# Two matmuls on idle operands behind each expert tile's up product

## The chip, the cores and the metric

The kernel runs on one core of one Trainium2 chip. The metric is device time in microseconds (us) of one execution. Times before are those of three runs of the kernel, and of one more execution that the profiler recorded.

## What is computed

A macaron layer over 4 x 256 = 1024 tokens of width 256: a feed-forward block with a mixture of experts, an attention block, and the same feed-forward block again.

```python
x = L0_attn_x
x = x + 0.5 * _L0_ffn_ref(_layernorm(x, axis=-1), ...)
x = x + _L0_attn_ref(_layernorm(x, axis=-1), ...)       # 16 heads of 128, causal
x = x + 0.5 * _L0_ffn_ref(_layernorm(x, axis=-1), ...)

# _L0_ffn_ref: a shared expert of width 704, and 8 experts of width 176, two per token
gu = x @ shared_gate_up_w.T
g, u = jnp.split(gu, 2, axis=-1)
shared = jax.nn.silu(g) * u @ shared_down_w.T
...
gu_e = jnp.einsum('th,eih->tei', x, w1)
ge, ue = jnp.split(gu_e, 2, axis=-1)
he = jax.nn.silu(ge) * ue
ye = jnp.einsum('tei,ehi->teh', he, w2)
out = jnp.einsum('teh,te->th', ye, combine.astype(x.dtype)) + shared
```

## The kernel before

The program has three stages: the first feed-forward block (called f0 here), the attention, and the second feed-forward block (f1). Every engine works through its own list in program order, and the engines meet at semaphores.

**Precision.** Each fp32 operand is kept as a high part and a low part, and a product is three matmuls into one bank: high by high, high by low, low by high. `split_matmuls` (L183 to L185) issues the three; `stacked_matmuls` (L189, L190) issues two, where both parts lie in one operand.

**The expert loop.** The router sorts the token-expert pairs into NM = 23 tiles of 128 rows, each of one expert. `run_pe` of a feed-forward stage works on three tiles at a time. Its `step(m, b)` is, on TensorE:

- `tile_in(m + 1)`: two transposes (L1132) of the gathered tile into a bank of `pair_x`; ScalarE (`tile_high`, L626) and VectorE (`tile_low`, L852) then make its high and low parts.
- `up(m)`: two times three matmuls of 352 columns. ScalarE takes the silu (L678) and VectorE multiplies (L931).
- `inner_turn(m - 1)`: two transposes (L1180, L1181) of the product of the tile before, into bank 5 - b. ScalarE (L674) and VectorE (L924, L926) make the parts.
- `down(m - 2)`: five matmuls of 256 columns (L183 to L185, L189, L190). ScalarE's `tile_out` (L685) copies the result into a ring `ye` of YR = 6 buffers.

Steps 3 to 21, 19 in each feed-forward stage, are issued by `step`. The first tiles and the last one are written out apart. Each step is unrolled in the program.

**GpSimd's queue.** `gather(m)` (L566) fetches the rows of tile m with an indirect DMA, up to XR = 10 tiles ahead, and `scatter(m)` (L572) writes the rows of tile m back to memory, OUT_LAG = 12 places behind the gathers: twelve gathers, then gather and scatter by turns, then the last twelve scatters. `tile_out(m)` waits until scatter m - 6 has landed, since it fills the same buffer.

**After the loop.** TensorE does the rest of the shared expert (`shared_up`, `second_down`). In f0 it then issues 22 matmuls on idle operands (`keep_warm`, `WARM[2]`) and the transposes of the next norm (`norm_turn`, L241), which wait for the normalised rows from VectorE (`norm_apply`, L233). VectorE, in its order: the last `shared_mul` and `shared_low`, then the adds of the scattered rows (`add`, L967), which wait for SyncE to load them back (L535) once the last scatter has landed. f1 ends with these adds and the output DMAs.

The rows of the trace name `keep_warm`'s matmul L196; its operand is `rank_w`.

Of the kernel before, what the change touches and what calls it, by code (L numbers as in the profile page):

```python
# [38 lines left out]
WARM = (24, 4, 22)  # L39
OUT_LAG = 12  # L40
XR = 10
YR = 6
NST = 4
NIN = 8
# [59 lines left out]
def macaron(nc, x_in, consts, wgate, wgu, wd, w1, w2, wqkv, wo, bqkv, bo, out):  # L104
    ctx = ExitStack()
    with ctx:
        def sbuf(name, shape, dt=FP32, stack=ctx):
            return stack.enter_context(nc.sbuf_tensor(name, shape, dt))

        def sem(name):  # L110
            return ctx.enter_context(nc.semaphore(name))
# [35 lines left out]
        y_before = [0] * NT  # L147
        s_xe = [sem(f"s_xe{b}") for b in range(XR)]
        s_yst = [sem(f"s_yst{b}") for b in range(YR)]
        s_in = [sem(f"s_in{b}") for b in range(NIN)]  # L150
# [7 lines left out]
        area = sbuf("area", [P, NST * STW])  # L158
        assert QKV + (XR + YR - NT - 2) * D <= NST * STW and QKV + 2 * TOK + 2 * D <= 2 * NE * D
        w_raw, wo_raw = area[:, 0:QKV], area[:, QKV:QKV + 2 * D]  # L160
# [19 lines left out]
        def split_matmuls(pe, psum, lhs, rhs, first, last):  # L180


            pe.matmul(psum, lhs[0], rhs[0], start=first, stop=False)  # L183
            pe.matmul(psum, lhs[0], rhs[1], start=False, stop=False)  # L184
            return pe.matmul(psum, lhs[1], rhs[0], start=False, stop=last)  # L185
# [6 lines left out]
        def keep_warm(pe, b, count):  # L192


            for _ in range(count):
                pe.matmul(bank[b][:, 0:2 * P], rank_w[:, 0, :], rank_w[:, :, :].rearrange("p a b -> p (a b)"),  # L196
                          start=True, stop=True)
# [70 lines left out]
        def ffn(tag, first, n, after):  # L268
# [7 lines left out]
            with loc:  # L276
                def sb(name, shape, dt=FP32):
                    return sbuf(f"{name}_{tag}", shape, dt, loc)
# [11 lines left out]
                lgT = [rows[:, a, :] for a in range(4)]  # L290
                spare = [area[:, QKV + (2 + b) * D:QKV + (3 + b) * D] for b in range(XR + YR - NT - len(lgT))]
                xe = [xn[:, b, :] for b in range(NT)] + spare[:XR - NT]
                ye = lgT + spare[XR - NT:]
                assert len(xe) == XR and len(ye) == YR
                xeT_h = [sb(f"xeT_h{b}", [P, KD * P], FP32R) for b in range(2)]
# [84 lines left out]
                def ring_uses(m, depth):  # L380

                    return (0 if first else -(-(NM - m % depth) // depth)) + m // depth
# [67 lines left out]
                def up_bank(m):  # L450

                    return bank[4 + m if m < 2 else pair_up + m % 2]
# [42 lines left out]
                def run_sp(sp):  # L495
# [35 lines left out]

                    for b in range(YR):
                        sp.wait_ge(s_yst[b], 16 * ring_uses(b + (NM - 1 - b) // YR * YR, YR) + 16)
                    for j in range(NT):
# [467 lines left out]
                def run_pe(pe):  # L1002
# [125 lines left out]
                    def tile_in(r, b):  # L1128

                        pe.wait_ge(s_xe[r % XR], 16 * (ring_uses(r, XR) + 1))  # L1130
                        for k in range(KD):
                            last = pe.transpose(bank[pair_x + b][:, k * P:(k + 1) * P],  # L1132
                                                xe[r % XR][:, k * P:(k + 1) * P], ident)
                        last.then_inc(s_tx, 1)
# [24 lines left out]
                    def expert(reg):  # L1159
                        return pe.snap(reg, min_val=0, max_val=NE - 1)  # L1160
# [6 lines left out]
                    def up(m, b):  # L1167
                        e = expert(e_up)
                        pe.wait_ge(s_txh, m + 1)
                        pe.wait_ge(s_txl, m + 1)  # L1170
                        for k in range(KD):
                            part = slice(k * P, (k + 1) * P)
                            last = split_matmuls(pe, up_bank(m)[:, 0:2 * IM],
                                                 (xeT_h[b][:, part], xeT_l[b][:, part]),
                                                 (w1_h[:, e, k, :], w1_l[:, e, k, :]), k == 0, k == KD - 1)
                        last.then_inc(s_eu, 1)

                    def inner_turn(m, b):
                        pe.wait_ge(s_em, m + 1)
                        pe.transpose(bank[4 + b][:, 0:P], he[b][:, 0:P], ident)  # L1180
                        pe.transpose(bank[4 + b][:, P:2 * P],  # L1181
                                     he[b][:, IM - P:IM], ident).then_inc(s_th, 1)

                    def down(m, b, guard=True, more=True):
                        e = expert(e_down)
                        pe.wait_ge(s_thh, m + 1)
                        pe.wait_ge(s_thl, 2 * (m + 1))
                        if guard:

                            pe.wait_ge(s_ye, m - 1)  # L1190
                        y = bank[6 + b][:, 0:D]
                        split_matmuls(pe, y, (heT_h[b][0:I1, 0:P], heT_l[b][:, :]),
                                      (w2_h[0:I1, e, 0, :], w2_l[0:I1, e, 0, :]), True, False)
                        if more:
                            next_experts(m + 3)
                        stacked_matmuls(pe, y, heT_h[b][:, P:2 * P],
                                        w2_h[:, e, 1, :], w2_l[:, e, 1, :]).then_inc(s_ed, 1)

                    def step(m, b, guard=True):

                        tile_in(m + 1, 1 - b)
                        up(m, b)
                        inner_turn(m - 1, 1 - b)
                        down(m - 2, b, guard)

# [27 lines left out]
                    down(0, 0, False)  # L1233
                    pe.wait_ge(s_hl, latest + 1)
                    step(3, 1, False)
                    for m in range(4, NM - 1):
                        step(m, m % 2)
# [628 lines left out]
```

## Time and profile before

| what | value |
|---|---|
| median of 3 runs | 522.7 us (522.5 to 522.79) |
| the profiled execution, its own time | 521.75 us |
| its span, first to last instruction | 519.9 us |
| mean granted TensorE clock | 0.997 of full |
| PE busy | 504.0 us, 97% of the span, 3337 matmuls |
| DVE, ACT, POOL busy | 348.1, 276.3, 277.6 us |

The profiled execution took 0.95 us less than the median of the runs. What lies outside its span (1.85 us) is start and end of the program. Matmuls are pipelined, so a matmul's duration is its latency. What one adds to a stream of them is the distance between two of them, which is read from the starts, or from the pieces of the chain that ended last.

### The profile page before, as it was taken

Reading aid. Unit: us, or ns where it says so; the run is one execution under the profiler, and the core shown is the slowest. Engines: PE = TensorE matmul, PEld = TensorE weight load, DVE = VectorE, ACT = ScalarE, POOL = GpSimd, SP = SyncE. Lnnn points to the kernel's source line nnn. Section 1 sums busy time; section 2 is a strip of 40 time slices with the busy share of each in tenths; the row PEclk is TensorE's granted clock in tenths of the full one; section 3 lists DMA queues with packets and bytes.
Section 4 is the critical chain, followed back from the end, with each engine's and each line's share of the span. In section 5 each row is a group of like instructions: output and inputs, shape, how many; then the busy total and the mean of one; then the engine's idle time right before and its main releaser. Section 6 shows DMA issues by size and latency. Waiting matters only on the chain.

```text
span 519.9 us, 10690 instructions
## 1 busy us (share of the span) xinstructions
PE 504.0 (97%) x3337; PEld 453.1 (87%) x3337; DVE 348.1 (67%) x922; ACT 276.3 (53%) x815; POOL 277.6 (53%) x367
## 2 busy tenths in 40 slices
PE   8999999998999999999999999999999999999994
PEld 4787999887798998999988989999988788899884
DVE  5698766488464775856846847658558578766546
ACT  4983666614462663645636736546445465466540
POOL 1896777822861671652734716716542242677740
PEclk9999999999999999999999999999999999999998
DMA  8952333252001001010010010010001240233335
GB/s 282 396 175 57 108 102 102 102 163 71 21 1 61 2 22 61 20 61 0 20 61 0 20 61 11 18 52 20 0 2 40 82 123 1 81 106 104 107 125 191
DMA packets 20128, 39.41 MB, mean 76 GB/s; under 512 B 2944, under 2 KB 10496, under 8 KB 20096
## 3 DMA queue, kind: packets, MB, share of 16 engines
q1 hardware_dynamic: 15680, 26.92, 15.7%
q0 software_dynamic: 4416, 12.06, 7.3%
q8 instruction: 20, 0.33, 0.3%
q14 instruction: 12, 0.10, 0.1%
HBM read 29.80 MB, written 9.18 MB: 75 GB/s over the span
## 4 chain that ended last, share of the span: by engine, by line
PE 86%; DVE 5%; DMA 4%; POOL 2%; issue 1%; ACT 1%; SPq 1%; DVEq 0%; POOLq 0%; ACTq 0%
PE bank L183 20%; PE bank L185 20%; PE bank L184 19%; PE bank L1696 5%; PE bank L1708 4%; PE bank L1695 3%; PE bank L1737 3%; DMA xn<-y_by_token 2%; PE bank L1132 2%; PE bank L1008 1%; PE bank L189 1%; PE bank L1735 1%; DVE x_res L967 1%; PE bank L190 1%; PE bank L241 1%
## 5 line engine op out<-in xcount | busy, mean ns | idle before, releaser
L1440 POOL TENSOR_TENSOR s_a<-s_a,rr_a 128x128 f32<-128x128 f32 x64 | 25.7, 401 | 134.1 <-DVE rr_a L1557 133.2
L1490 ACT ACTIVATE s_a<-s_a,mn_a 128x128 f32<-128x128 f32 (+1 forms) x128 | 57.1, 458 | 18.6 <-DVE mn_a L1551 18.4
L183 PE MATMUL bank<-xT_h,area_h 128*128 128x512 f32 x124 | 51.3, 414 | 0.0
L1483 ACT ACTIVATE qk_a<-bank,bias_a 128x512 f32<-128x512 f32 x32 | 22.0, 688 | 50.8 <-PE bank L185 48.5
L185 PE MATMUL bank<-xT_h,area_l 128*128 128x512 f32 x124 | 48.6, 392 | 0.0
L184 PE MATMUL bank<-xT_l,area_h 128*128 128x512 f32 x124 | 48.5, 391 | 0.0
L566 POOL DMA_INDIRECT xn<-x_normed,tok_i_f x38 | 37.1, 977 | 20.1 <-issue 9.4
L1505 ACT ACTIVATE area_h<-bank,bias_a 128x256 fp32r<-128x256 f32 x64 | 29.0, 478 | 29.3 <-PE bank L1737 28.6
L1539 DVE TENSOR_SCALAR qk_a<-bank,bias_a 128x512 f32<-128x512 f32 x32 | 24.0, 750 | 29.9 <-PE bank L185 29.9
L1547 DVE SCALAR_TENSOR_TENSOR s_a<-bank,cst 128x384 f32<-128x384 f32 x64 | 35.1, 549 | 8.4 <-PE bank L1696 8.3
L1551 DVE TENSOR_REDUCE mn_a<-s_a 128x1 f32<-128x128 f32 (+1 forms) x128 | 39.1, 347 | 2.2
L183 PE MATMUL bank<-area_h,xT_h 128*128 128x256 f32 x128 | 40.2, 314 | 0.0
L1442 POOL TENSOR_TENSOR s_a<-s_a,rr_a 128x256 f32<-128x256 f32 x64 | 39.3, 614 | 0.0
L183 PE MATMUL bank<-area_h 128*128 128x256 f32 x128 | 38.5, 301 | 0.0
L1696 PE MATMUL bank<-qk_a 128*128 128x256 f32 x128 | 38.2, 380 | 0.0
L572 POOL DMA_INDIRECT y_by_token<-rows_f,place_f x32 | 31.4, 982 | 9.7 <-issue 8.2
L185 PE MATMUL bank<-area_h,xT_l 128*128 128x256 f32 x128 | 36.2, 283 | 0.0
L185 PE MATMUL bank<-area_h,area_l 128*128 128x256 f32 x128 | 36.1, 282 | 0.0
L184 PE MATMUL bank<-area_l,xT_h 128*128 128x256 f32 x128 | 36.1, 282 | 0.0
L184 PE MATMUL bank<-area_l,area_h 128*128 128x256 f32 x128 | 36.1, 282 | 0.0
L1568 DVE SCALAR_TENSOR_TENSOR area_l<-bank,bias_a,area_h 128x256 fp32r<-128x256 f32 x64 | 30.1, 478 | 8.4 <-ACT area_h L1505 7.8
L183 PE MATMUL bank<-xT_h,wgu_h 128*128 128x512 f32 x88 | 35.3, 401 | 0.0
(210 smaller groups left out, 1710.8 us busy)
## 6 DMA issues: line engine op xcount, KB each, us to landing
area<-in_wqkv SPq DMA_DIRECT2D x8, 768.0 KB, 4.3
area_r<-in_w SPq DMA_DIRECT2D x16, 256.0 KB, 3.9
w_r<-in_w SPq DMA_DIRECT2D x8, 352.0 KB, 7.6
x_normed<-xn SPq DMA_DIRECT2D x4, 512.0 KB, 4.9
area<-in_wo SPq DMA_DIRECT2D x8, 256.0 KB, 2.6
xn<-y_by_token SPq DMA_DIRECT2D x8, 256.0 KB, 4.1
x_res<-in_x_in SPq DMA_DIRECT2D x4, 256.0 KB, 4.3
wgu_r<-in_wgu SPq DMA_DIRECT2D x4, 256.0 KB, 6.3
```

Of the source, the lines that this page charges most:

```text
L183: pe.matmul(psum, lhs[0], rhs[0], start=first, stop=False)
L184: pe.matmul(psum, lhs[0], rhs[1], start=False, stop=False)
L185: return pe.matmul(psum, lhs[1], rhs[0], start=False, stop=last)
L566: pool.indirect_dma_start(xe[m % XR], None, xd, bass.IndirectOffsetOnAxis(ap=tok_i[:, m:m + 1], axis=0)).then_inc(s_xe[m % XR], 16)
L572: pool.indirect_dma_start(yd, bass.IndirectOffsetOnAxis(ap=place[:, m:m + 1], axis=0), ye[m % YR], None).then_inc(s_yst[m % YR], 16)
L1442: pool.tensor_tensor(s[b][:, P:3 * P], s[b][:, P:3 * P], rr[:, b, 1:2].to_broadcast([P, 2 * P]), ALU.mult).then_inc(s_p, 1)
L1490: act.activation(s[b][:, cols], s[b][:, cols], ACT.Exp, bias=mn[:, b, t:t + 1], scale=-1.0, accum_out=rs[:, b, t:t + 1]).then_inc(s_e, 1)
L1505: act.activation(zT_h[:, h, bt * SEQ:(bt + 1) * SEQ], bank[ZB[u % 2]][:, 0:SEQ], ACT.Identity, bias=bias[:, 2, h:h + 1]).then_inc(s_zh, 1)
L1547: dve.scalar_tensor_tensor(s[b][:, :], bank[3 + u % 2][:, 0:3 * P], -INV_SCALE, cst[:, C_MASK:C_MASK + 3 * P], ALU.mult, ALU.max).then_inc ...
L1551: dve.tensor_reduce(mn[:, b, t:t + 1], s[b][:, cols], op=ALU.min, axis=AX.X).then_inc(s_mn, 1)
L1568: dve.scalar_tensor_tensor(zT_l[:, h, cols], bank[ZB[u % 2]][:, 0:SEQ], bias[:, 2, h:h + 1], zT_h[:, h, cols].bitcast(FP32), ALU.add, ALU. ...
L1696: pe.matmul(b[:, P:3 * P], q[:, t0 + P:t0 + 2 * P], k[:, t0:t0 + 2 * P], start=True, stop=True).then_inc(s_sc, 1)
```

## The change

A constant and one call. Between `up` and `inner_turn` of every step, TensorE issues two more matmuls of 256 columns on `rank_w`, a bf16 operand that is constant since the first stage, and writes them to bank 5 - b, columns 0 to 255. `inner_turn` of the same step overwrites these columns. Nothing reads what the two matmuls write, and they carry no wait.

```diff
@@ -39,6 +39,7 @@
 WARM = (24, 4, 22)
 OUT_LAG = 12
 XR = 10
+LOOP_WARM = 2
 YR = 6
@@ -1200,6 +1201,7 @@
 
                         tile_in(m + 1, 1 - b)
                         up(m, b)
+                        keep_warm(pe, 5 - b, LOOP_WARM)
                         inner_turn(m - 1, 1 - b)
                         down(m - 2, b, guard)
```

TensorE's order at step 3 of f0, the first one with the pair. Before, from the second half of `up(3)` on:

```order
L183 ISA
L183 MATMUL bank<-w_h,xeT_h_f 128x352
L184 REGISTER_ALU
L184 MATMUL bank<-w_l,xeT_h_f 128x352
L185 MATMUL bank<-w_h,xeT_l_f 128x352
L1180 MATMUL bank<-cst,he_f 128x128
L1181 MATMUL bank<-cst,he_f 128x128
```

The same place of the change, where every line number is one or two higher:

```order
L184 ISA
L184 MATMUL bank<-w_h,xeT_h_f 128x352
L185 REGISTER_ALU
L185 MATMUL bank<-w_l,xeT_h_f 128x352
L186 MATMUL bank<-w_h,xeT_l_f 128x352
L197 MATMUL bank<-rank_w 128x256 x2
L1181 MATMUL bank<-cst,he_f 128x128
L1182 MATMUL bank<-cst,he_f 128x128
```

The pair stands between the last matmul of `up` and the first transpose of `inner_turn`, and the rows around it are as they were. TensorE's list grows by 38 such rows of two matmuls, 19 in f0 and 19 in f1.

TensorE's order in the change behind the last step of f0, where `up(22)` follows outside `step`:

```order
L184 ISA
L184 MATMUL bank<-w_h,xeT_h_f 128x352
L185 REGISTER_ALU
L185 MATMUL bank<-w_l,xeT_h_f 128x352
L186 MATMUL bank<-w_h,xeT_l_f 128x352
L1181 MATMUL bank<-cst,he_f 128x128
L1182 MATMUL bank<-cst,he_f 128x128
```

Here no pair was added: the last tile's `up`, `inner_turn` and `down` are as before, and so is the shared expert's work behind them. The other engines' lists are unchanged.

## Rows read from the trace of the kernel before

**Rows 1.** The chain that ended last, by engine, from the page.

```profile
PE 86%; DVE 5%; DMA 4%; POOL 2%; issue 1%; ACT 1%; SPq 1%; DVEq 0%; POOLq 0%; ACTq 0%
```

**Rows 2.** Windows: stretch, its us, busy of five engines, clock, DMA share, GB/s.

```profile
56.00:94.00 38.00, 38.00 (x283) 37.30 (x282) 25.21 (x75) 23.43 (x76) 28.85 (x31) 1.00 0.33 104
460.00:480.00 20.00, 20.00 (x151) 19.73 (x150) 13.45 (x40) 12.41 (x40) 15.37 (x16) 1.00 0.33 106
```

**Rows 3.** The chain in one step of f0: start, us, what.

```profile
66.66 0.11 PE bank L1180
66.77 0.11 PE bank L1181
66.88 0.12 PE bank L183
...
68.66 0.11 PE bank L1180
```

**Rows 4.** Timeline of TensorE, the loop of f0: its first row, the row behind.

```profile
55.20 0.38 PE L1132 MATMUL bank<-cst,xn 128*128 128x128 f32 x2
93.82 0.42 PE L183 MATMUL bank<-w_h,xeT_h_f 128*128 x1
```

**Rows 5.** Timeline of TensorE where the same filler stands already.

```profile
112.35 2.58 PE L196 MATMUL bank<-rank_w 128*128 128x256 bf16 x22
115.05 1.41 PE L241 MATMUL bank<-cst,xn 128*128 128x128 f32 x8
...
129.82 0.71 PE L196 MATMUL bank<-rank_w 128*128 128x256 bf16 x5 [0.68 <-DVE v_plain L1533]
130.37 1.04 PE L241 MATMUL bank<-cst,xn 128*128 128x128 f32 x8
```

**Rows 6.** Timeline of VectorE behind the loop of f0.

```profile
107.15 0.94 DVE L967 SCALAR_TENSOR_TENSOR x_res<-xn,gates_r_f,x_res 128x256 f32<-128x256 f32 x2
...
109.29 0.48 DVE L967 SCALAR_TENSOR_TENSOR x_res<-xn,gates_r_f,x_res 128x256 f32<-128x256 f32 x1 [0.40 <-DMA xn<-y_by_token]
110.00 0.48 DVE L967 SCALAR_TENSOR_TENSOR x_res<-xn,gates_r_f,x_res 128x256 f32<-128x256 f32 x1 [0.22 <-DMA xn<-y_by_token]
...
114.58 1.38 DVE L233 TENSOR_SCALAR xn<-x_res,mv,rstd 128x256 f32<-128x256 f32 x4
```

**Rows 7.** Timelines of ScalarE and GpSimd: the last tiles of f0.

```profile
98.11 0.38 ACT L685 ACTIVATE rows_f<-bank 128x256 f32<-128x256 f32 x1
99.84 0.97 POOL L572 DMA_INDIRECT y_by_token<-rows_f,place_f  x1 [0.30 <-issue]
101.11 0.97 POOL L572 DMA_INDIRECT y_by_token<-area,place_f  x1 [0.30 <-issue]
```

**Rows 8.** Timelines around 484 us in f1, by engine.

```profile
480.25 0.99 POOL L572 DMA_INDIRECT y_by_token<-rows_f,place_f  x1 [0.30 <-issue]
484.63 0.38 ACT L685 ACTIVATE rows_f<-bank 128x256 f32<-128x256 f32 x1 [2.18 <-DMA y_by_token<-rows_f,place_f]
485.32 0.42 DVE L852 TENSOR_TENSOR xeT_l_f<-bank,xeT_h_f 128x256 fp32r<-128x256 f32 x1 [2.14 <-ACT xeT_h_f L626]
485.99 0.19 PEld L183 LDWEIGHTS bank<-w_h,xeT_h_f 128*128 128x128 f32 x1 [1.22 <-issue]
```

**Rows 9.** Timelines of ScalarE and GpSimd: the last tiles of f1.

```profile
498.53 0.38 ACT L685 ACTIVATE rows_f<-bank 128x256 f32<-128x256 f32 x1
499.45 0.97 POOL L572 DMA_INDIRECT y_by_token<-rows_f,place_f  x1 [0.30 <-issue]
500.72 0.97 POOL L572 DMA_INDIRECT y_by_token<-area,place_f  x1 [0.30 <-issue]
```

**Rows 10.** Timeline of VectorE behind the loop of f1.

```profile
507.60 0.88 DVE L967 SCALAR_TENSOR_TENSOR x_res<-xn,gates_r_f,x_res 128x256 f32<-128x256 f32 x2
...
510.10 0.48 DVE L967 SCALAR_TENSOR_TENSOR x_res<-xn,gates_r_f,x_res 128x256 f32<-128x256 f32 x1 [0.37 <-DMA xn<-y_by_token]
...
515.49 0.88 DVE L760 SCALAR_TENSOR_TENSOR x_res<-bank,gates_r_f,x_res 128x256 f32<-128x256 f32 x2
```

## The prediction

> **What bounds the kernel now.** I read the chain that ended last first. TensorE holds 86% of it [rows 1], so an edit to TensorE's list counts unless the place of the edit is off that chain. Then the windows of the two expert loops: TensorE is busy for all 38.00 of 38 us in f0 and all 20.00 of 20 us in f1, and the granted clock is 1.00 in both, its upper level of 2.4 GHz [rows 2]. A busy row alone proves little, since matmuls overlap. The chain settles it: from one L1180 to the next is 68.66 - 66.66 = 2.00 us, filled with matmul pieces of 0.11 or 0.12 us and the six wider ones of `up`, with no piece of another engine between them [rows 3]. All 19 steps of f0 take 93.82 - 55.20 = 38.62 us, 2.03 each [rows 4]. So a step is a closed stream of matmuls and has no hole of its own; the 0.03 over the sum of the pieces is all the slack it has.
>
> There are waits around the loops, though, and they decide how much of a longer loop arrives at the end. GpSimd issues its DMAs back to back with a constant 0.30 us between them, labelled issue, up to the last scatter of f0 and of f1 [rows 7, 9]. In f1 TensorE overtakes this queue once: scatter 8 starts at 480.25, ScalarE's `tile_out(14)`, which fills the same buffer, has waited 2.18 us for it at 484.63, behind it in ScalarE's order stands the high part that `up` needs, VectorE's low part waits 2.14 us for that, and TensorE's next weight load comes 1.22 us late [rows 8].
>
> **What the change adds.** 76 matmuls of 256 columns in bf16, in 38 pairs, 19 in each loop, and nothing else: no wait, no DMA, no work on another engine. The bank they fill was read out a step ago: `down` of the tile before has waited for both readers, so no reader is held up.
>
> *Price of one.* The same instruction stands elsewhere in the trace: 22 in a row take 2.58 us. With the last one's latency taken off, 0.27 as for one alone, (2.58 - 0.27) / 21 = 0.110 us each. A transpose of 128 columns in fp32 behind five of them starts at 130.37, (130.37 - 129.82) / 5 = 0.110 from the last one too, so the way back to fp32 weights costs nothing [rows 5]. Between `up` and `inner_turn` I take 0.11 each, a pair at 0.22, and a loop at 19 x 0.22 = 4.18 us. The bounds: from below, the 0.03 us per step over the sum of the pieces is a hole that the pair fills, 19 x 0.19 = 3.6; from above, the 0.12 of an fp32 product of the same width [rows 3], 19 x 0.24 = 4.6.
>
> The Trainium skill gives another price (TensorE: Matmul & The Clock Gate, section "Back-to-back issue gap"): in a real stream of weight loads and matmuls about 81 ns at 128 columns and 131 ns at 512. An estimate between the two for 256 columns is 98 ns, a pair 0.20, a loop 3.7 us, and the sum below would be 0.9 us lower. The rows of this very instruction say 0.110, and I stay with them.
>
> *f0, what arrives.* Everything of TensorE behind the loop starts 4.18 later: `second_down` ends, and the 22 fillers follow, which stand in the list and are issued whether anybody waits or not. They end at 112.35 + 22 x 0.11 = 114.77 before, 118.95 after. The first transpose started at 115.05, so TensorE had waited 0.28 for VectorE [rows 5]. VectorE's `shared_mul` and `shared_low` follow TensorE's shared products, so its adds begin at 107.15 + 4.18 = 111.33. They stood idle for 0.40 and 0.22 us for rows loaded back from memory [rows 6]. Are these still late? `tile_out(21)` ends at 98.11 + 0.38 = 98.49, its scatter started 1.35 later at 99.84 because the queue was behind. After, the tile ends at 102.67, its scatter starts at about 102.8, the last one 1.27 behind at 104.0 [rows 7]: 2.9 later than before. So the loads come 2.9 later and VectorE 4.2 later; both holes, 0.62, close. The last normalised row is ready at 114.58 + 1.38 + 4.18 - 0.62 = 119.52 instead of 115.96. TensorE turns eight blocks from 118.95 on, dense, and ends at 118.95 + 7 x 0.11 + 0.27 = 119.99, against 115.05 + 1.41 = 116.46. The attention starts 3.5 us later. VectorE, TensorE and the queue all moved by about that, so nothing in the attention is expected to give any of it back.
>
> *f1, what arrives.* `tile_out(14)` stands behind 14 pairs, 14 x 0.22 = 3.08 us. It was at most 2.18 us early for scatter 8, and that scatter is issued when it was, since GpSimd's queue there runs at the pace of its own issues and not at TensorE's. So the stall of 1.22 us goes, and the loop ends 4.18 - 1.22 = 2.96 later. What is late next: the scatters. `tile_out(21)` ended at 498.53 + 0.38 = 498.91, after at 501.87; its scatter starts at about 502.0 and the last one at 503.2 instead of 500.72 [rows 9], 2.5 later. VectorE's adds begin 2.96 later and lose the hole of 0.37 at 510.10 [rows 10], and from there to the last instruction they are dense: 2.96 - 0.37 = 2.6. The scatters' 2.5 gives the same within 0.1.
>
> *Sum.* 3.5 + 2.6 = 6.1 us. On the profiled execution's own 521.75 that is 527.9; its time lay 0.95 under the median of the runs, so on the median it is 522.7 + 6.1 = 528.8.
>
> **Rivals.**
>
> *The full price.* The stall in f1 is not removed, or comes back at another tile, and the holes of VectorE stay: 2 x 4.18 = 8.4, 531.1 us. For it: the loop's order on ScalarE is tight, and the scatters' landing is not the same for each. Against it: 3.08 against 2.18. I give it 0.12.
>
> *The list, not the array, sets part of a step.* The step has register and load instructions in TensorE's list, and the 0.03 us per step may be these. If the pair covers more than that, for instance waits that the modelled ends hide, the sum falls to 3 to 5 us, 525.7 to 527.7. For it: each step holds a load of the next tile's expert number. Against it: the pieces add up to 2.00. I give it 0.10.
>
> *GpSimd's queue is the bound of both loops, and the pair is free.* From the first gather to the last scatter this queue never rests, and scatter 21 of f0 started 1.35 us after its tile was ready [rows 7]. If all that follows hung on the last scatter alone, the first microseconds of a longer loop would cost nothing: no change, 522.7. It decides only if TensorE's own work behind the loop has 4.18 us to spare. The rows say that it has 0.28 [rows 5]. I give it 0.03.
>
> *The clock.* Four of a step's fifteen matmuls are transposes. If the chip granted less than full speed in the loop, filler of plain matmuls could pay for itself. The rows have 1.00 in both loops, so there is nothing to win: 0.00 us [rows 2]. I give it 0.01. The Trainium skill says that a transpose does not count as work for the clock gate in the same way as a plain matmul (same page, "Part 4: PE-mode transpose"). By that rule the pair would be the cure of a loop rich in transposes, and the kernel would be faster; the granted clock of this loop says that it needs none.
>
> *Something costs more than its stream:* a switch between bf16 and fp32 weights inside the closed stream, at 0.05 or more per pair, which the five fillers in a half-idle place would not show. 38 x 0.05 = 1.9 on top, 530.7 or more. I give it 0.04.
>
> **How the numbers follow.** The forecast above has 0.70: 528.8, from 527.6 (both loops at 3.6) to 529.6 (both at 4.6). The range for 8 in 10 reaches down into the second rival and up to the first: 527.1 to 531.1. A measurement of this kernel can tell about 0.2%, 1.0 us, from no change. Slower by more: all cases but the free pair and the clock, 0.96. Same: 0.03. Faster: 0.01.
>
> **What would show it.** Right: steps of f0 of about 2.25 us; L197 at distances of 0.11; the clock still 1.00; no wait of ScalarE for a scatter near 484 us in f1 and no late weight load behind it; the last scatter about 3 us later in f0 and 2.5 in f1 beyond the shift of f0; the attention as long as before. Wrong: a step of 2.1 or less would mean that the stream had a hole that the chain does not show; a stall that stays in f1 would make it the full price; a step above 2.3, a cost of switching weights.

## The result and the profile after

| | before | the change |
|---|---|---|
| median of 6 runs | 522.51 us (522.0 to 522.79) | 528.49 us (527.9 to 529.37) |
| ratio, 95% interval | | 1.0117 (1.0104 to 1.013) |
| profiled execution, its own time | 521.75 us | 527.59 us |
| its span | 519.9 us | 525.8 us |

The change costs 6.0 us (5.4 to 6.8 by the interval). In the forms below every line number of the changed kernel is one or two above that of before.

The page of the changed kernel, its busy times and its chain by engine:

```profile
PE 511.5 (97%) x3413; PEld 457.1 (87%) x3413; DVE 347.9 (66%) x922; ACT 280.4 (53%) x815; POOL 277.9 (53%) x367
...
PE 92%; DVE 5%; issue 1%; ACT 1%; POOL 1%; DVEq 0%
```

TensorE has 76 matmuls more and 7.5 us more of busy time. The chain of before [rows 1] had 4% of DMA and 2% of GpSimd in it, which are the scatters and the loads behind them. In this execution the DMA is gone from it: TensorE arrives last instead, and this is where the slack went. (Other executions of the same kernel still have a scatter and a load in their chain at the end of f1; see "How many fillers".)

The windows of the two loops, in the columns of [rows 2]:

```profile
56.00:98.00 42.00, 42.00 (x321) 39.24 (x321) 25.37 (x76) 25.43 (x75) 31.97 (x33) 1.00 0.33 105
460.00:482.00 22.00, 22.00 (x170) 20.60 (x169) 13.44 (x40) 13.35 (x40) 16.82 (x18) 1.00 0.33 102
```

The granted clock is 1.00 as before. The share of weight loads fell from 37.30 of 38 to 39.24 of 42: the weights of one filler load in 0.10 us, those of the other matmuls of a step in 0.14 to 0.19.

One step in the chain, which answers to [rows 3]:

```profile
66.45 0.23 PE bank L197 x2
66.69 0.11 PE bank L1181
66.80 0.11 PE bank L1182
66.91 0.12 PE bank L184
...
68.68 0.23 PE bank L197 x2
68.92 0.11 PE bank L1181
```

A step is 68.68 - 66.45 = 2.23 us. It was 2.00. The pair stands in the chain in full, with 0.23.

The timeline of TensorE, first row of each loop and the row behind it, for f0 as in [rows 4] and for f1:

```profile
56.05 0.38 PE L1133 MATMUL bank<-cst,xn 128*128 128x128 f32 x2
...
98.60 0.33 PE L184 MATMUL bank<-w_h,xeT_h_f 128*128 x1
...
458.11 0.38 PE L1133 MATMUL bank<-cst,xn 128*128 128x128 f32 x2
...
500.66 0.33 PE L184 MATMUL bank<-w_h,xeT_h_f 128*128 x1
```

Both loops take 42.55 us. Before, the one of f0 took 38.62, and the one of f1 took 40.17, from these two rows of before:

```profile
454.07 0.38 PE L1132 MATMUL bank<-cst,xn 128*128 128x128 f32 x2
...
494.24 0.43 PE L183 MATMUL bank<-w_h,xeT_h_f 128*128 x1
```

So the loops grew by 3.93 and 2.38 us for the same 19 pairs. Near 484 us of before, ScalarE had waited 2.18 us for a landed scatter [rows 8]. The changed kernel's waits of ScalarE from 455 to 505 us (who waited for whom, us in total, times, longest) are these and two smaller ones:

```profile
ACT he_f L679 <- PE bank L186: 11.4, 21, 0.8
ACT rows_f L686 <- PE bank L191: 3.9, 15, 0.9
ACT area L686 <- PE bank L191: 1.3, 6, 0.2
```

No wait for a DMA is among them, nor in f0. All its waits are for TensorE.

Behind the loop of f0, TensorE's fillers and transposes (answering to [rows 5]) and VectorE's adds ([rows 6]):

```profile
117.02 2.58 PE L197 MATMUL bank<-rank_w 128*128 128x256 bf16 x22
119.43 1.04 PE L242 MATMUL bank<-cst,xn 128*128 128x128 f32 x8
```

```profile
111.82 0.88 DVE L968 SCALAR_TENSOR_TENSOR x_res<-xn,gates_r_f,x_res 128x256 f32<-128x256 f32 x2
...
113.41 0.88 DVE L968 SCALAR_TENSOR_TENSOR x_res<-xn,gates_r_f,x_res 128x256 f32<-128x256 f32 x2
...
118.39 1.38 DVE L234 TENSOR_SCALAR xn<-x_res,mv,rstd 128x256 f32<-128x256 f32 x4
```

The transposes follow the fillers at once: 119.43 - 117.02 = 2.41 = 22 x 0.11, where before the gap was 2.70. VectorE's two holes for loaded rows are closed. The normalised rows come 118.39 - 114.58 = 3.81 us later, the adds 4.67 later: 0.86 came back. The last scatters, which answer to [rows 7, 9]:

```profile
103.44 0.97 POOL L573 DMA_INDIRECT y_by_token<-rows_f,place_f  x1 [1.24 <-ACT rows_f L686]
104.72 0.97 POOL L573 DMA_INDIRECT y_by_token<-area,place_f  x1 [0.30 <-issue]
...
505.50 0.97 POOL L573 DMA_INDIRECT y_by_token<-rows_f,place_f  x1 [1.23 <-ACT rows_f L686]
506.77 0.97 POOL L573 DMA_INDIRECT y_by_token<-area,place_f  x1 [0.30 <-issue]
```

GpSimd now waits for ScalarE's tile (1.24 and 1.23 us idle), where before only its own 0.30 stood between two issues. So for its last scatters the queue follows TensorE; up to 95.7 us in f0 and 499.7 us in f1 it still issues with 0.30 between, as before. The last scatter starts 3.6 us later in f0 and 6.05 later in f1, of which 4.04 is the later start of the f1 loop.

The sum of the two profiles, from landmarks in their rows: the f0 loop starts 0.85 us later, which has nothing to do with the change (below); f0's loop +3.93; from its end to ScalarE's first read of the turned norm -0.76; the attention +0.02; f1's loop +2.38; from there to the end -0.58. Together 5.84, and the spans of 519.9 and 525.8 us differ by that.

### The profile page after: what moved, and what is told of

Read it like the earlier page. It is cut to its first block, busy times and chain, and to the rows that moved or that the text cites. A ratio compares the mean times of both kernels' runs of the same rounds, so it can differ in the third digit from the quotient of the medians.

```text
span 525.8 us, 10842 instructions
## 1 busy us (share of the span) xinstructions
PE 511.5 (97%) x3413; PEld 457.1 (87%) x3413; DVE 347.9 (66%) x922; ACT 280.4 (53%) x815; POOL 277.9 (53%) x367
## 4 chain that ended last, share of the span: by engine, by line
PE 92%; DVE 5%; issue 1%; ACT 1%; POOL 1%; DVEq 0%
PE bank L184 22%; PE bank L186 21%; PE bank L185 21%; PE bank L1698 5%; PE bank L1710 4%; PE bank L1697 3%; PE bank L1739 3%; PE bank L197 2%; PE bank L1133 2%; PE bank L1009 2%; PE bank L190 1%; PE bank L191 1%; PE bank L1737 1%; DVE x_res L968 1%; PE bank L1181 1%; PE bank L1182 1%
## 5 line engine op out<-in xcount | busy, mean ns | idle before, releaser
L185 PE MATMUL bank<-xT_l,area_h 128*128 128x512 f32 x124 | 48.5, 391 | 0.0
L1553 DVE TENSOR_REDUCE mn_a<-s_a 128x1 f32<-128x128 f32 (+1 forms) x128 | 39.2, 347 | 2.2
L184 PE MATMUL bank<-area_h,xT_h 128*128 128x256 f32 x128 | 40.2, 314 | 0.0
L185 PE MATMUL bank<-area_l,area_h 128*128 128x256 f32 x128 | 36.1, 282 | 0.0
L185 PE MATMUL bank<-area_l,xT_h 128*128 128x256 f32 x128 | 36.1, 282 | 0.0
```

The source lines that it names most:

```text
L1553: dve.tensor_reduce(mn[:, b, t:t + 1], s[b][:, cols], op=ALU.min, axis=AX.X).then_inc(s_mn, 1)
```

## Experiments

Three groups of runs, each group on one chip with runs of the kernel before beside it. Loop durations are read as above, from the first `tile_in` of the 19 steps to the first matmul behind them.

### The pair in one loop only

```diff
-                        keep_warm(pe, 5 - b, LOOP_WARM)
+                        keep_warm(pe, 5 - b, 0 if first else LOOP_WARM)   # f1_only
+                        keep_warm(pe, 5 - b, LOOP_WARM if first else 0)   # f0_only
```

> The pair stands only in the loop of f1. My theory: the loop grows by 19 x 0.23 = 4.4 us, the stall of 1.22 us near 484 us goes, VectorE's hole of 0.37 us closes: about 2.6 us over before, 525.1. The full-price theory: nothing is taken back, 4.2 to 4.4 us, 526.8. The theory that something changes ahead of the loops (the profile of the change had its f0 loop start 0.85 us later): then also here the f0 loop starts late although it has no pair; if that was scatter between executions, its start varies among these kernels with no regard to the edit.

Measured: 525.11 us against 522.78, ratio 1.0043 (1.0026 to 1.006), so +2.3 us (1.4 to 3.1). The full price of 4.2 is outside.

> The pair stands only in the loop of f0. My theory: 4.2 to 4.4 us on TensorE, less the holes of VectorE of 0.62 us and TensorE's wait of 0.28 us behind the fillers: 3.6 us over before, 526.1; the f1 loop keeps its late weight load of about 1.2 us. Full price: 4.2 to 4.4 us, 526.8. GpSimd's queue as the bound: clearly under 3 us.

Measured: 524.88 us, ratio 1.0056 (1.0038 to 1.0074), so +2.9 by the ratio and 2.1 by the medians (2.0 to 3.9 by the interval). That is below the 3.6 expected, though the interval takes it in. Both figures are also under the 3 us that the rival of GpSimd's queue had asked for, so the time alone doesn't refute that rival; the profile does. With the pair, this f0 loop takes 42.54 us in steps of 2.23, and without it 38.6 to 39.3 us, although the queue is the same. Together the two kernels add up to 5.2 by the ratios and 4.4 by the medians, less than the 6.0 of the change but within what the intervals allow. Nothing is seen to pass from one loop to the other: the attention between them takes 337.6 to 337.8 us in every profile.

The loop without the pair in each of these kernels is a second look at the loop of before. ScalarE's wait in the f0 loop of the kernel with the pair in f1 only, and its two in the f1 loop of the other:

```profile
ACT rows_f L686 <- DMA y_by_token<-rows_f,place_f: 1.3, 1, 1.3
```

```profile
ACT rows_f L686 <- DMA y_by_token<-rows_f,place_f: 1.2, 1, 1.2
ACT area L686 <- DMA y_by_token<-area,place_f: 0.8, 1, 0.8
```

These two loops took 39.31 us (f0) and 39.22 us (f1). So the wait for a landed scatter belongs to each filler-free loop, in f0 as in f1, and its length differs between executions: in the profile of before it was mild in f0 (0.7 and 0.7 on ScalarE, TensorE hardly late) and hard in f1. The four filler-free loops took 38.62, 39.31, 40.17 and 39.22, on average 39.33. The length of the wait goes with the time that one scatter takes to land. Most land 2.4 us after their start. The one behind the hard stall of before is this piece of its chain:

```profile
480.25 4.30 DMA y_by_token<-rows_f,place_f
```

The scatters behind the waits of 1.3 and 1.2 us took 4.06 and 3.96 us, the one behind the first mild wait 2.93. So a long stall takes both, a queue that is behind and a scatter that lands slowly. Why some land slowly, no run here shows.

The start of the f0 loop lay at 55.3 to 55.6 us in all four kernels of this group, the one with four fillers included, at 56.05 in the profile of the change, and at 55.4 in two more executions of it: it varies whether or not a pair stands behind it.

### How many fillers

```diff
-LOOP_WARM = 2
+LOOP_WARM = 1        # warm1, dose1; 4 in warm4, 3 in dose3, 2 (the change) in after_again, dose2
```

> One filler per step in both loops. My theory: the slack is taken first, whatever the filler: 19 x 0.11 = 2.1 us per loop, f0 gives 2.1 - 0.6 = 1.5, f1 gives 2.1 - 1.2 - 0.4 = 0.5 (14 x 0.11 = 1.54 us of delay at tile 14 is more than the 1.22 by which TensorE was late), together 2.0 us, 524.5, a third of what two fillers cost. Full price: half of two fillers, 3.0 us or, with nothing taken back, 4.2 us: 525.5 to 526.7. In the profile the step is 2.11 us if each filler costs 0.11, and 2.13 if a fixed cost of changing operand type (0.01 to 0.02 us per step) comes on top.

> Four fillers per step in both loops. My theory: 8.4 us per loop, less the same slack as with two (0.6 in f0, 1.6 in f1): 14.5 us over before, 537.0; two fillers more than the change cost the full 8.4 us. A step of 2.44 us by 0.11 each, 2.45 with a fixed cost of changing operand type, 2.47 if each costs 0.117. A theory in which fillers cost nothing while another engine is the bound would give clearly less than 8 us over the change.

Measured: one filler 523.67 us, ratio 1.0017 (1.0008 to 1.0027), +0.9 us (0.4 to 1.4) where 2.0 was expected. Four fillers 535.7, ratio 1.0247 (1.023 to 1.0264), +12.9 us (12.0 to 13.8) where 14.5 was expected. They are low by 1.1 and 1.6 us. The slack was larger than I had it from one profile, as the four loops above show. The expectation that the last two of four fillers cost the full 8.4 us missed too: 12.9 - 6.0 = 6.9 in time, though the loops grow by 2 x (46.71 - 42.55) = 8.3. By the profiles, most of the rest lies behind the loop of f1 (below).

> The change once more, unaltered, beside the next three and on their chip, since one filler gave less than forecast. If the slack is as I have it from the loops of six profiles (a loop without filler lasts 38.6 to 40.2 us and meets the waits for landed scatters, one with any filler lasts 19 steps to within 0.2), then two fillers lie 4.2 us over one filler, 527.9, and about 5.2 over before. If the first result stands as it was, 5.9 to 6.0 over before. Its f0 loop starts anywhere between 55.2 and 56.1 us, as in the other profiles.

Measured: 528.62 us against 522.5, ratio 1.0119 (1.0091 to 1.0147), +6.2. The first result stands.

> One filler per step, again, now on the same chip as two and three. Six profiles give a loop without filler 39.3 us on average and with one filler 40.5; behind the loop of f0 0.95 us come back, in f1 0.3 to 0.5: 2 x 1.2 - 0.95 - 0.4 = 1.0 us over before. If the slack is what the front of my theory had, 2.0.

> Two fillers, the change. By the loops of the profiles 2 x (42.55 - 39.33) - 0.95 - 0.45 = 5.0 us over before, and 4.1 over one filler. The two comparisons so far gave 6.0 and 6.2 over before. If these hold, two fillers cost some 5 us more than one, and 1 us of the change is not in the loops.

> Three fillers: a step of 2.34 us, a loop of 44.6, 2 x 2.09 = 4.2 us over two fillers and 9.2 over before by the loops. If two fillers have an extra of 1 us that one and four do not have, three lie nearer to 3.2 over two.

Measured on one chip: 523.82, 528.27 and 532.13 us for one, two and three fillers against 522.8; ratios 1.0017 (1.0002 to 1.0033), 1.0105 (1.0074 to 1.0136), 1.0184 (1.0154 to 1.0214): +0.9, +5.5 and +9.6 us.

One piece of each chain, for one, three and four fillers:

```profile
69.60 0.13 PE bank L197
```

```profile
68.47 0.34 PE bank L197 x3
```

```profile
69.32 0.45 PE bank L197 x4
```

| fillers per step | step (median) | f0 loop, f1 loop | two loops over 2 x 39.33 | time over before |
|---|---|---|---|---|
| 0 | 2.00 | 38.6 to 40.2 | 0 | 0 |
| 1 | 2.13 | 40.51, 40.49 | 2.3 | 0.9, 0.9 |
| 2 | 2.23 | 42.55, 42.55 | 6.4 | 6.0, 6.2, 5.5 |
| 3 | 2.34 | 44.65, 44.69 | 10.7 | 9.6 |
| 4 | 2.45 | 46.71, 46.71 | 14.8 | 12.9 |

The first filler costs 0.13 of a step, each further one 0.10 to 0.11. With any filler the 19 steps are even but for the first, which is about 0.1 longer (2.36 with the pair). Without one the others are not even either, and the first filler of a step is paid to a good part out of that.

The traces show where most of this unevenness sits. Between L185 and L189 of `down`, TensorE's list has the load of an expert number (`next_experts`, L1165). Here are a usual step of before and an uneven one: the weight loads on both sides, and that load (its ns, three times, and its start):

```profile
78.94 0.19 PEld L185 LDWEIGHTS bank<-area_h,heT_l_f 112*128 112x128 f32 x1
79.06 0.19 PEld L189 LDWEIGHTS bank<-area_h,heT_h_f 128*128 128x128 f32 x1
L1165 PEldq TENSOR_LOAD <-tile_e_f x1: 297/297/297, 78.6 to 78.6; - x1
...
82.94 0.19 PEld L185 LDWEIGHTS bank<-area_h,heT_l_f 112*128 112x128 f32 x1
83.18 0.19 PEld L189 LDWEIGHTS bank<-area_h,heT_h_f 128*128 128x128 f32 x1
L1165 PEldq TENSOR_LOAD <-tile_e_f x1: 300/300/300, 82.7 to 82.7; - x1
```

In the second the weights of L189 come 0.24 us behind those of L185 instead of 0.12, and the step is 0.10 us longer. Three steps of before's f0 loop are late at this place, by 0.09 to 0.11 us, 0.30 in all. In each, the matmul of L189 starts 0.16 to 0.17 us after the expert's load has ended, and in the other 16 steps 0.24 us or more after it. In every loop with a filler it is 0.28 or more, and no step is late there. That fits TensorE waiting for this load; no run moved the load, so it is read from the traces and not tested.

From the column of the loops to the measured time another 1 to 2 us come back behind the loops. For two fillers only 0.2 to 0.9 does, where the profile of the change shows 0.76 and 0.58. Two more profiles of the same kernel show why two fillers look dearer than the line through one and four. In `after_again` the last scatter of f1 is slow to land, and VectorE waits for the rows after all:

```profile
506.07 4.39 DMA y_by_token<-area,place_f
```

```profile
513.49 0.48 DVE L968 SCALAR_TENSOR_TENSOR x_res<-xn,gates_r_f,x_res 128x256 f32<-128x256 f32 x1 [0.34 <-DMA xn<-y_by_token]
...
516.37 0.48 DVE L968 SCALAR_TENSOR_TENSOR x_res<-xn,gates_r_f,x_res 128x256 f32<-128x256 f32 x1 [0.46 <-DMA xn<-y_by_token]
```

In `dose2` that scatter took 3.50 us. From the f1 loop to the last instruction these two executions need 26.5 and 25.9 us, before needed 25.7, and the profile of the change 25.1, with a last scatter that landed in 2.42. With one, three and four fillers the last scatter landed in 2.4 us each time, and VectorE had no such hole. So in f1 the hole of VectorE doesn't close in every execution of the change.

### The scatters two places earlier

```diff
-OUT_LAG = 12
+OUT_LAG = 10         # lag10_before without, lag10_after with the pair
```

> The kernel before, with the scatters two places earlier in GpSimd's queue (OUT_LAG 10 in place of 12), so that each ring buffer is free 2.5 us earlier while the loop runs. My theory, that the late scatters alone made the filler-free loops longer than 19 steps: no wait of ScalarE for a scatter, both loops 38.2 to 38.6 us. The time hardly moves all the same, 0 to 1.0 us faster, since the last scatter stays where the queue's own issues put it and VectorE then waits for the rows. The theory that the extra length comes from TensorE's own instruction stream: the loops stay at 38.6 to 40.2.

Measured: 522.72 us against 522.5, ratio 1.0008 (0.9994 to 1.0021): the same. ScalarE's waits in the f1 loop:

```profile
ACT he_f L678 <- PE bank L185: 10.8, 20, 0.6
ACT rows_f L685 <- PE bank L190: 4.1, 15, 0.8
...
ACT area L685 <- PE bank L190: 1.8, 7, 0.4
```

The wait for a scatter is gone, though the scatter that starts at 481.29 us took 3.8 us to land here too, and the f1 loop takes 38.56 us instead of 39.2 to 40.2:

```profile
454.95 0.38 PE L1132 MATMUL bank<-cst,xn 128*128 128x128 f32 x2
...
493.51 0.40 PE L183 MATMUL bank<-w_h,xeT_h_f 128*128 x1
```

So the late scatters made the f1 loop long. The f0 loop took 38.82, no less than before and more than the 38.6 expected: 0.6 and 0.8 us over 19 steps of 2.00 remain in filler-free loops with no such wait. For this part the trace favours the other theory, that the extra length comes from TensorE's own list: 0.5 us in f0 and 0.4 in f1 lie in steps that are late between L185 and L190, the place of the expert's load. The kernel did not get faster, since VectorE then stands at the end of f1 for the loaded rows:

```profile
510.45 0.49 DVE L967 SCALAR_TENSOR_TENSOR x_res<-xn,gates_r_f,x_res 128x256 f32<-128x256 f32 x1 [1.27 <-DMA xn<-y_by_token]
```

> The change with the scatters two places earlier (OUT_LAG 10). Nothing in its loops waited for a scatter with 12, so nothing changes: steps of 2.23 us, loops of 42.6, the same time as the change to within 0.5 us. Against the kernel before with lag 10 each of its loops is longer by the full 19 x 0.23 = 4.4 us, none of it taken back inside the loop; what comes back does so behind it, in VectorE's holes.

Measured: 528.75 us, ratio 1.0106 (1.0076 to 1.0136). Steps of 2.23, loops of 42.54 and 42.51. Nothing in the changed kernel's loops waited for the ring, and nothing changed. Against the filler-free loops with lag 10 they grew by 3.7 and 4.0 us, not by the full 4.4 expected: with the scatters out of the way, the uneven steps alone still give back 0.4 to 0.7 us per loop, and the expectation that nothing is taken back inside the loop missed.

### The pair ahead of the up product

```diff
                         tile_in(m + 1, 1 - b)
+                        keep_warm(pe, 5 - b, LOOP_WARM)
                         up(m, b)
-                        keep_warm(pe, 5 - b, LOOP_WARM)
                         inner_turn(m - 1, 1 - b)
```

> The same two fillers, ahead of the up product of the step in place of behind it. My theory, a closed stream in which only the sum counts: the same step of 2.23 us and the same time as the change, within 0.5 us. A theory in which the place matters (the reader of the up product gets its result 0.23 us later, but the tile's low part has 0.23 us more): a different step, or a stall of one of the two kinds.

Measured: 528.0 us, ratio 1.0115 (1.008 to 1.015), +6.0 by the ratio and 5.5 by the medians. The step is 2.21 where 2.23 was expected, and the chain has the pair at 0.22, not 0.23:

```profile
66.74 0.22 PE bank L197 x2
66.96 0.16 PE bank L184
```

Place and neighbours are worth 0.02 us per step. This is a small thing, and the total does not show it.

## Why the prediction was right, and where it was off

The forecast was 528.8, the measured median 528.49, and the range of the likeliest case held it. Point by point:

**The closed stream** was right. The chain has the pair in full, no other engine's piece stands in a step, and the step grows with each filler by its own price up to four. The rival in which the queue of GpSimd makes the pair free falls with it, and so does the clock: 1.00 before and after.

**The price of a pair** was put at 0.22 and measured 0.23. The missing 0.01 belongs to the first filler: 0.13 for one alone, then 0.10 to 0.11. The long rows of fillers in the trace of before could not show it, since a row of 22 has one first filler. This term is 19 x 0.01 = 0.2 us per loop too small.

**The loop of f0** was said to grow by 4.18, with no slack of its own. It grew by 3.93 in the pair of profiles, though 19 x 0.23 is 4.37: 0.44 us by which steps of before were uneven vanished. I had such a hole as the lower bound of a loop, 3.6, and took it at zero in the sum. Of the 0.44, 0.30 lies in three steps whose weight load stands behind the load of the expert's number, the very instruction that I had named for the second rival. The second kernel with a filler-free f0 loop had it at 39.31, with a wait for a scatter that the one profile of before hardly shows. The step that failed here is "so a step has no hole of its own": true of the usual step, not of all 19.

**The stall of f1** was right in place and mechanism: 14 pairs delay tile 14 by more than the 2.18 us of its wait, and the wait is gone. Its size was 1.22, the time by which one weight load was late. The loop of before was longer by 40.17 - 38.62 = 1.55 us than that of f0, and it grew by 2.38 where I had 2.96. With the scatters moved ahead the f1 loop of before falls to 38.56, which shows the cause. That the stall was as long as 1.22 was chance: that scatter took 4.30 us to land, where most take 2.4.

**Behind the loops** I had 0.65 us coming back in f0 and 0.37 in f1; the profiles have 0.76 and 0.58. But "from there to the last instruction they are dense" holds for f1 in the profile of the change alone. In two more executions VectorE stood idle there for 1.1 and 0.6 us, where before it was 0.37, and nothing came back. The scatters' wait for TensorE came as forecast: 3.6 us later in f0, of which 0.85 is the later start, so 2.8 where I had 2.9; in f1 6.05 - 4.04 = 2.0 where I had 2.5.

**The sum.** The terms were 3.5 + 2.6. The profiles have 3.93 - 0.76 = 3.2 and 2.38 - 0.58 = 1.8, and 0.85 from a loop that started later, which lies ahead of every pair. So the forecast hit the median more closely than its terms deserve, and that is luck: the loops were priced 0.8 us too high in all, and the waits behind f1, which I had as gone, came back in other executions. The last group of runs gives +5.5, between the 5.0 and the 6.1. Of the second rival, in which a part of the pair is hidden, some was true, 0.4 us in f0 and more in f1, and the terms of the profiles, 5.0 without the later start, lie at the upper edge of its 3 to 5; the first, the full price of 8.4, was wrong by over 2 us in every comparison.

The Trainium skill's price for a matmul in a real stream (TensorE: Matmul & The Clock Gate, "Back-to-back issue gap"), 98 ns by an estimate between its two sizes, was weighed against 0.110 of the trace. The steps with two to four fillers have 0.10 to 0.11 for each further one, so the trace's own row stands, with the page's estimate at its lower edge. The same page's rule that transposes do not count as work for the clock gate like plain matmuls ("Part 4: PE-mode transpose") changed nothing here: with four transposes among the fifteen matmuls of a step, the clock stood at 1.00 without the fillers.

## What to carry to other kernels

Filler on an engine that is a closed stream costs its own duration, and only waits elsewhere in the loop pay for it: look for the engine that overtakes a queue and is held up once, because there the first microseconds of filler are cheap and the rest are not. Such a stall differs from execution to execution, so read its size from every loop and run that has it, not from one row. And before filler is added for the clock's sake, read the granted clock of that stretch: at 1.00 there is nothing to buy.

## What the runs showed of the hardware

One filler in a step costs 0.13 us and each further one 0.10 to 0.11; put between two transposes and an fp32 product instead of behind that product, two cost 0.21 in place of 0.23. In 19 steps without filler TensorE lost 0.4 to 0.6 us to small uneven gaps even where nothing waited for a DMA; with one filler per step it was 0.05. What these gaps are the profile doesn't say. I did not expect a stream that is busy without a break to become more even by having more in it.
